# Gated feed-forward, eight batches on one core: the second half of the next x prepared one step later, its low parts made ahead of the maximum, and one x fetched earlier

### Which function is being tuned?

```python
def reference(x, cond, norm_w, up_w, down_w):      # x (8, 512, 512), up_w (4096, 512), down_w (512, 2048)
    scale = cond @ norm_w.T + 1.0
    ms = jnp.mean(x * x, axis=-1, keepdims=True)
    h = x * (scale[:, None, :] * jax.lax.rsqrt(ms + 1e-6))
    val, gate = jnp.split(h @ up_w.T, 2, axis=-1)
    h = val * jax.nn.gelu(gate, approximate=False)
    hq = act_quant(h)          # 127 / max|h| of the row, rounded, clipped, scaled back
    wq = weight_quant(down_w)  # ternary
    return hq @ wq.T + x
```

### Which lines change?

The third and fourth part of the next x (the second half) go one step later on most of their way: copy, transpose of the fourth, mixing, first high part. The low parts 0, 2 and 3 keep their step or move by one, and in a step all of them now come after the addition of the value and before the maximum (`largest`), where before they stood ahead of the quantisation. The fetch of x of batch 2 moves from behind the load of slot 1 for batch 1 to behind the store of tile 12 in batch 0, and a load of down_w moves behind the load of slot 2.

```diff
-    XT_AT = {6: 0, 7: 1, 8: 2, 11: 3}
-    XF_AT = {6: 0, 7: 1, 10: 2, 11: 3}
-    XMIX_AT = {8: 0, 12: 1}
-    XHI_AT = {8: 0, 9: 1, 12: 2, 13: 3}
-    XLO_AT = {9: 0, 10: 1, 13: 2, 14: 3}
+    XT_AT = {6: 0, 7: 1, 8: 2, 12: 3}
+    XF_AT = {6: 0, 7: 1, 11: 2, 12: 3}
+    XMIX_AT = {8: 0, 13: 1}
+    XHI_AT = {8: 0, 9: 1, 13: 2, 14: 3}
+    XLO_AT = {8: 0, 9: 1, 13: 2, 14: 3}
@@ SyncE, steps of batch 0
                 if s >= KEPT:
                     store_slot(s)
+                if s == FT - 4:
+                    sp.wait_ge(xT_psum, 2 * KT)
+                    load_x(2)
                 if s == FT - 2:
                     load_dw(0, PIECES)
...
             for s in (1, 2):
                 sp.wait_ge(w_stored[ring_of(s)], 16 * LOADS[ring_of(s)])
                 load_slot(1, s)
-                if s == 1:
+                if s == 2:
                     load_dw(1, PIECES + 1)
-                    sp.wait_ge(xT_psum, 2 * KT)
-                    load_x(2)
@@ VectorE, batch
                         if s == REFINE_AT:
                             refine(b + 1)
                             normalise(b + 1)
-                        if s in XLO_AT:
-                            x_low(b + 1, *divmod(XLO_AT[s], 2), XLO_AT[s] + 1)
...
                     hidden(of, before)
                     value(b, s)
+                    if not final and s in XLO_AT:
+                        x_low(b + 1, *divmod(XLO_AT[s], 2), XLO_AT[s] + 1)
                     largest(of, before)
```

### Where does the old version spend its time?

The page is one execution under the profiler, slowest core; times in us unless marked ns, Lnnn a source line. Parts: engine busy times, 40 slices in busy tenths (PEclk is TensorE's granted clock), DMA queues, the critical chain, the costliest instruction groups (busy, mean ns, idle before and its releaser), DMA issues.

```text
span 807.4 us, 18034 instructions
## 1 busy us (share of the span) xinstructions
PE 772.0 (96%) x6401; PEld 635.0 (79%) x6401; DVE 605.6 (75%) x852; ACT 443.2 (55%) x1025; POOL 255.6 (32%) x318
## 2 busy tenths in 40 slices
PE   5898988999799999999999999999999999999998
PEld 4687877788688877897788877898788877888753
DVE  5987987799568973899558973898558973887367
ACT  5687767587566643555446643555446643554323
POOL 3875966354422321123212321122212321111021
PEclk9999999999999999999999999999999999999999
DMA  5485764876465554654565554654565545555432
GB/s 207 169 264 170 239 226 175 309 243 218 160 223 198 185 187 148 223 206 145 188 213 200 184 169 151 230 203 140 193 219 195 182 162 162 188 187 175 133 126 83
DMA packets 37963, 152.90 MB, mean 189 GB/s; under 512 B 3608, under 2 KB 4128, under 8 KB 37920
## 3 DMA queue, kind: packets, MB, share of 16 engines
q1 hardware_dynamic: 37376, 152.06, 55.5%
q10 hardware_dynamic: 544, 0.27, 0.1%
HBM read 130.16 MB, written 22.15 MB: 189 GB/s over the span
## 4 chain that ended last, share of the span: by engine, by line
PE 71%; DVE 7%; DMA 1%; issue 1%; ACT 1%; SPq 0%; DVEq 0%; ACTq 0%
PE Y L1142 11%; PE A L1091 11%; PE A L1094 11%; PE A L1093 11%; PE B L1091 8%; PE B L1094 8%; PE B L1093 8%; DVE h L872 2%; DMA wslots<-w_scratch 1%; DVE h L838 1%; PE X L1039 1%; DVE h L832 1%; DVE mpart L851 1%; PE X L1131 1%; DVE q L877 1%
## 5 line engine op out<-in xcount | busy, mean ns | idle before, releaser
L1091 PE MATMUL A<-xT,wslots 128*128 (+1 forms) x1024 | 280.9, 274 | 13.4 <-ACT snapC L616 9.1
L1093 PE MATMUL A<-xT,wslots 128*128 (+1 forms) x1024 | 280.9, 274 | 0.0
L1094 PE MATMUL A<-xT,wslots 128*128 (+1 forms) x1024 | 280.9, 274 | 0.0
L509 POOL TENSOR_TENSOR snapC<-snapC 128x256 f32<-128x256 f32 x128 | 100.5, 785 | 503.4 <-ACT snapC L616 503.3
L1091 PE MATMUL B<-xT,wslots 128*128 (+1 forms) x768 | 210.4, 274 | 2.1 <-DVE h L832 2.1
L1093 PE MATMUL B<-xT,wslots 128*128 (+1 forms) x768 | 210.3, 274 | 0.0
L1094 PE MATMUL B<-xT,wslots 128*128 (+1 forms) x768 | 210.2, 274 | 0.0
L838 DVE SCALAR_TENSOR_TENSOR h<-h,c_all,g 128x512 f32<-128x512 f32 (+1 forms) x128 | 103.7, 810 | 111.0 <-ACT g L639 110.7
L1091 PEld LDWEIGHTS A<-xT,wslots 128*128 128x128 f16 x1024 | 100.7, 98 | 30.3 <-ACT snapC L616 11.0
L1093 PEld LDWEIGHTS A<-xT,wslots 128*128 128x128 f16 x1024 | 100.7, 98 | 14.6
L1094 PEld LDWEIGHTS A<-xT,wslots 128*128 128x128 f16 x1024 | 100.8, 98 | 12.2
(11 more groups left out here) (137 smaller groups left out, 944.0 us busy)
## 6 DMA issues: line engine op xcount, KB each, us to landing
wslots<-w_scratch SPq DMA_DIRECT2D x105, 896.0 KB, 4.6
w_scratch<-wslots SPq DMA_DIRECT2D x15, 896.0 KB, 5.2
wst<-in_L_cond_up_w_dram SPq DMA_DIRECT2D x16, 512.0 KB, 6.5
xin<-in_x_dram SPq DMA_DIRECT2D x8, 1024.0 KB, 7.5
dwb<-in_L_cond_down_w_dram SPq DMA_DIRECT2D x16, 512.0 KB, 4.4
wst<-in_x_dram SPq DMA_DIRECT2D x28, 256.0 KB, 5.3
out_dram<-wst SPq DMA_DIRECT2D x28, 256.0 KB, 2.1
xin<-in_x_dram SPq DMA_DIRECT2D x4, 256.0 KB, 4.1
```

Source lines behind the costliest of these rows:

```text
L509: pool.tensor_tensor(snapC[:, s % 2, 0:H], snapC[:, s % 2, 0:H], snapC[:, s % 2, H:T], ALU.add)\
L1091: pe.matmul(into, high, xh, start=(start and kp == 0), stop=False, skip_group_check=not start)
L1093: pe.matmul(into, high, xl, start=False, stop=False, skip_group_check=not start)
L1094: mm = pe.matmul(into, low, xh, start=False, stop=last, skip_group_check=not start)
```

### How fast was the old version?

| | |
|---|---|
| measured, median of 3 | 810.25 us (809.88 to 810.6) |
| span of the profiled execution | 807.4 us |
| TensorE busy | 772.0 us, 96% |
| VectorE, ScalarE, GpSimd busy | 75%, 55%, 32% |
| granted TensorE clock | 9 tenths or more in every slice |
| DMA | 189 GB/s over the span |
| one step of a later batch without a down tile | about 5.0 us (265.09 to 270.11 us, between two transposes of x) |
| GpSimd in batch 1, mixing of half an x | four operations of 0.73 us |
| GpSimd in batch 1, one clip of down_w | 1.12 us and 1.43 us |
| a down tile, 16 matmuls | 3.45 us |

### What did the forecast say?

The prediction took TensorE, busy 96% of the span, to bound the kernel. Its terms, -4.4 - 1.7 + 0.3 = -5.8 us, gave 804.5 us, range 803.2 to 807.0 us.

### What happened to the run time?

New time over old: 0.9912, so faster.

The changed kernel takes 802.53 us (802.14 to 803.26, 4 runs) against 810.18 us (809.88 to 810.6, 4 runs): 7.65 us less, a ratio of 0.9912 with a 95% interval of 0.9894 to 0.993. The forecast was 804.5 us, with a range of 803.2 to 807.0 us: the direction is right, the gain is larger than the range allowed.

A forecast was written before the change was run, and what follows sets the result against it.

The forecast's parts named there:

- The 4.4 us wait: Batch 1, step 10: low part about 2.6 us sooner and asked for one step later ends TensorE's wait, -4.4 us.
- VectorE's additions about 1 us ahead of their use: After the low part's move and later use, VectorE's additions were to come out about 1 us before they are needed.
- only its idle time can be won: Whole kernel: TensorE is busy 96% of the span, so a gain can come only from its waits.
- The fetch: Batch 1: x fetched some 20 us earlier, behind the store of tile 12, lets slot 2 land in time, -1.7 us.
- The price: Batch 1, steps 13 and 14: GpSimd's mixing and clipping together, ScalarE's rounding after its high part, +0.3 us.
- The later batches: Batches 2 to 6: TensorE's 0.3 us idle per batch comes from a late VectorE addition, untouched; about 0.
- The strongest way to the other side: Late gate sum in batch 1; later, VectorE and ScalarE waits cost 1.5 us in six batches: 813 us; slower 0.03.

### Why the gain was larger than forecast

**The main cause.** In step 10 of batch 1, ScalarE's copy of part 2 of the next x waited 4.9 us for a low part that VectorE made late, behind a maximum. It held back the snapshots (the copies of TensorE's results out of PSUM), and TensorE stood 4.4 us. Then it worked at half clock (granted 0.50, 1.2 GHz) for 2.8 us, another 1.4 us lost. The change takes away both, and with the preparation of x alone changed the kernel took 804.5 us against 810.55 us. The fetch of x moved alone brought the other part, 808.7 us against 810.55.

**The 4.4 us wait: right.** The forecast said that this copy's wait held the snapshots, and that the low part made about 2.6 us sooner and asked for a step later would end the wait entirely. The profile after has no wait there. It credited both halves of the change jointly; in fact the later step was enough. With the second half moved one step and nothing else the kernel took 804.0 us; with the low parts alone put ahead of the maximum it took 805.9 us and 1.9 us of the wait stayed. One reading beside it was wrong without a price: the forecast had VectorE's additions about 1 us ahead of their use, but in the step after that maximum one ended at 207.30 us, the matmul that waited for it began at 207.36, and TensorE stood 0.1 us (4.69 us busy of 4.80). With the second half moved alone this wait was 0.5 us.

**The step that failed: the sum counted the wait and not the clock behind it.** The forecast took TensorE's idle time as all there was to win ("only its idle time can be won"), and so priced the 4.4 us wait at 4.4 us, where it was worth 5.8. Of the 2.0 us between the forecast of 804.5 us and the measured 802.5 this is 1.4. The trace of before already held the other half: the windows show a granted clock of 0.50 from 208.80 to 211.60 us with 14 matmuls, where the same length at 1.00 has 28. By the distance of the matmuls that is 1.4 us. The proof that it is worth time is the run with only the low parts moved: the wait shrank by 2.5 us, the clock stayed at 1.00, and the way from the end of batch 0 to the first transpose of batch 2 became 3.75 us shorter. The Trainium skill, in "TensorE: Matmul & The Clock Gate", Part 1 (The HAM clock gate), says that the default state is the throttled one and that activity releases it, with only two levels, 1.2 and 2.4 GHz. By that rule the trace agrees: the granted clock is 0.50 behind the long wait and back at 1.00 from 212 us on, and in the kernel after it is 1.00 from 200 to 214 us.

**The fetch: right, its size less sure.** The forecast gave 1.7 us for slot 2 no longer standing behind 1 MB of x. That wait is gone in both profiled executions that have the fetch moved, and was 1.5 to 1.9 us in the six that have not. TensorE's other wait, for slot 1, is not decided by the change: it was 0.16, 0.20, 0.27, 0.65 and 0.67 us and once none with the fetch in its old place, 0.56 us and once none with it moved. Between the two profiles of the table all waits for slots together went from 1.9 to 0.6 us: 1.3 us. With the fetch alone moved the kernel took 808.7 us against 810.55, 1.9 us less (0.8 to 2.5 by the interval), so the measured time doesn't speak against 1.7.

**The price: right.** The forecast allowed 0.3 us, a guess at the size, for GpSimd having the mixing of x and the clipping of down_w in one step. GpSimd's clip ends at 219.57 us, its gate sum comes late, ScalarE's rounding follows its high part, and one wait of 0.3 us for a snapshot appears on TensorE:

```profile
217.95 1.62 POOL L531 TENSOR_SCALAR dwb<-dwb 128x1024 f32<-128x1024 f32 x1
220.41 0.51 ACT L640 ACTIVATE g<-snapC,c_all 128x256 f32<-128x256 f32 x1 [0.43 <-POOL snapC L510]
221.77 1.04 ACT L656 ACTIVATE wst<-dwb 128x1024 f16<-128x1024 f32 x1
223.13 0.28 PE L1092 MATMUL A<-xT,wslots 128*128 128x256 f16 x1 [0.30 <-ACT snapC L617]
```

**The later batches: right.** The forecast said about 0, because TensorE does a tile of the down product while ScalarE waits 4.5 us. From one batch's transpose to the next it is 90.48 us before and 90.51 us after, though ScalarE's wait is gone there too.

**The strongest way to the other side** was a pile-up on GpSimd in batch 1 and VectorE and ScalarE waiting on each other in later batches, 813 us. It did not come: TensorE's waits in the later batches are the same, 1.4 us in all, 0.3 a batch.

**The sum by what was measured.** 4.4 + 1.4 + 1.3 - 0.3 = 6.8 us; the traces show 6.94 us from the end of batch 0 to batch 2. That puts the kernel at 803.4 us, and it measured 802.5. The last 0.8 us isn't settled, and with the terms found alone the kernel would just have come out inside the forecast's range. The same is left over in every comparison: with the fetch alone, the preparation of x alone, the low parts alone and the second half alone the measured gain is 0.9, 1.3, 0.9 and 1.5 us larger than the shortening between the end of batch 0 and batch 2. So it seems to belong to the kernel before. Three profiled executions of the kernel before ended batch 0 at 140.70, 141.16 and 139.73 us and were otherwise alike to 0.1 us, so the level moves by more than this in batch 0 alone; but most executions of the kernel before are longer than all three (median span 808.8 us over 13 on one chip, against 807.4, and 808.0 and 806.6 on another chip), and where those longer ones lose it was not seen. One execution with only the fetch moved had the half clock for 4.7 us of work, which costs 2.3 us; whether the kernel before pays that in some executions is not shown. The mean granted clock speaks rather against it: it was 0.985 in 9 of the 13 executions, as in the profiled one of 808.0 us, which had the short stretch. That isn't a proof, since the clock in batch 0 varies too (0.88 to 0.98 over the first 70 us of the three profiles).

### What carries over to other kernels?

Price a TensorE wait with the granted clock behind it, read in stretches of a few microseconds, since slices of 20 us hid it here: ask for the clock and the number of matmuls in the first few microseconds after the wait, and add what they lose. Here 4.4 us of wait cost 5.8. A small cut of a long wait can then win more than it cuts: 2.5 us taken off saved 3.75.

Where one engine's queue is blocked by a piece of side work, the cheap cure is to ask for the result a step later. Here a step of about 5 us stood against a lateness of 4.9 us on ScalarE: 1.5 us of ScalarE's wait stayed, but TensorE no longer stood for it. Reordering the maker was needed only in small part. Look also for the one stage in which nothing covers the wait: ScalarE stood for the same reason in batch 1 and in the later batches, and only batch 1, which has no down product, paid. That the down product is what covers the wait is read from the trace; no run took it away.

### What did the runs show of the hardware?

- After 4.4 us of idle TensorE the granted clock was at half in each of the four profiled executions that had this wait; in the kernel before it fell about 4 us into the wait, with only the fetch moved about 2.3 us into it. The work at half clock that followed was 2.8 us in three executions and 4.7 us in one. In a wait of 1.9 us, with the low parts alone moved, it did not fall.
- Batch 0 of the same program ended at 139.73 to 141.16 us in three executions, while the next 124 us agreed to 0.1 us. For differences under 1 us the distance between two instructions in the middle of the program was steadier than the span.
